# A two-block attention kernel on eight cores: the first output half of the middle tensor in a 512-column and two 256-column parts, its group average placed inside the next block

### What does this kernel compute?

```python
# block 1 (group norm with 32 groups)
xn  = group_norm(x, gn_w, gn_b)
q, k, v = split(einsum('oc,bcn->bon', qkv_w, xn))        # 8 heads of 32
att = einsum('bhdn,bhen->bhde', softmax(k, over n), v)
out = einsum('bhde,bhdn->bhen', att, q)
y   = x + einsum('oc,bcn->bon', proj_w, out) + proj_b
# block 2 (group norm with 8 groups of 32 channels)
yn  = group_norm(y, gn1_w, gn1_b)
q, k, v = split(einsum('bcn,oc->bon', yn, w_qkv))
ctx = einsum('bhdn,bhen->bhde', softmax(k, over d), v)
out = einsum('bhde,bhdn->bhen', ctx, softmax(q, over n))
out = einsum('bcn,oc->bon', out, w_out) + b_out
return y + group_norm(out, gn2_w, gn2_b)
```

### What does the change do?

The block y (0,1) is made in two parts of 256 columns, each with its own six matmuls, in two PSUM banks (bank 1, and bank 4, for which TensorE waits until `m` of half 1 has been read). The statistics of half 0 are four bn_stats of 256 columns instead of two of 512, and three copies to `ys` take the place of two. The group average of half 0 stands in the middle of y (1,0), after four of its six matmuls, instead of behind it. The copy of `attq` for half 0 is in two pieces of 128 columns, each with its own count, and the product with the projection waits for the piece it needs. The first key and value tile of half 0, `kv(0, 0, 0)`, stands between the two chunks of the queries' `yn_lo` matmuls instead of behind them, and the group average of half 1 now comes behind `kv(0, 1, 0)`.

```diff
--- before.py
+++ after.py
@@ -128,6 +128,7 @@
         sum_scratch = sb("sum_scratch", [P, 2, BANK])
         o_cross = sb("o_cross", [P, 2])
         gn_raw = sb("gn_raw", [P, 3, CH, NJ, 6])
+        gn_raw_first = sb("gn_raw_first", [P, 4, 6])
         gn_aggr = sb("gn_aggr", [P, 3, CH, 2])
         gn_chan = sb("gn_chan", [P, 3, CH, 3])
         gn_shift = sb("gn_shift", [P, 3, CH])
@@ -148,6 +149,8 @@
         m_ps = lambda oh, c: psum[:, 6 - 2 * oh + c, 0:P]
         y_bias_ps = lambda oh: psum[:, 7, oh:oh + 1]
         y_bank = k0_bank
+        Y_LATE = [psum[:, 1, 0:BANK // 2], psum[:, 4, 0:BANK // 2]]
+        Y_COPIES, FIRST_COPIES, FIRST_STATS = 5, 3, 4
 
 
         q1_bank = lambda h, j: psum[:, 4 + 2 * h + j, :]
@@ -394,10 +397,10 @@
 
             def m(h, oh):
 
-                pe.wait_ge(attq_ready[h], 1)
-                if (h, oh) == (0, 0):
-                    pe.wait_ge(p0_loaded, 16)
                 for c in range(CH):
+                    pe.wait_ge(attq_ready[h], c + 1 if h == 0 else 1)
+                    if (h, oh, c) == (0, 0, 0):
+                        pe.wait_ge(p0_loaded, 16)
                     mm = pe.matmul(m_ps(oh, c), lhsT=attq[:, h, tile(c)], rhs=p0[:, h, tile(oh)], start=h == 0, stop=h == CH - 1)
                     if h == CH - 1:
                         mm.then_inc(m_mm, 1)
@@ -428,6 +431,18 @@
                                    start=first and c == h, stop=last and c != h)
                 return mm
 
+            def y_late(q):
+
+                cols = (lower, upper)[q]
+                if q == 1:
+                    pe.wait_ge(m_lo_ready, 2 * CH)
+                    pe.wait_ge(m_raw_ready, CH)
+                for m_part, x_part in ((m_hi, x_hi), (m_hi, x_lo), (m_lo, x_hi)):
+                    for c in range(CH):
+                        mm = pe.matmul(Y_LATE[q], lhsT=m_part[:, c, tile(0)], rhs=x_part[:, c, cols],
+                                       start=m_part is m_hi and x_part is x_hi and c == 0, stop=m_part is m_lo and c == CH - 1)
+                mm.then_inc(y_mm, 1)
+
             def y_block(h, j):
                 y(h, j, m_hi, x_hi, True, False)
                 y(h, j, m_hi, x_lo, False, False)
@@ -441,10 +456,13 @@
                 mm.then_inc(y_bias_mm, 1)
 
             y_block(0, 0)
-            y_block(0, 1)
+            y_late(0)
+            y_late(1)
             y_offset(0)
-            y_block(1, 0)
+            y(1, 0, m_hi, x_hi, True, False)
+            y(1, 0, m_hi, x_lo, False, False)
             group_average(Y, 0)
+            y(1, 0, m_lo, x_hi, False, True).then_inc(y_mm, 1)
             y_block(1, 1)
             y_offset(1)
 
@@ -463,6 +481,9 @@
                             pe.matmul(q1_bank(h, j), lhsT=w[:, 0, Q_COL + h * P:Q_COL + (h + 1) * P], rhs=yn_hi[:, 0, chunk(j)],
                                       start=w is w1_hi, stop=False)
                 for j in range(NJ):
+                    if j == NJ - 1:
+                        pe.wait_ge(y_ready, 1)
+                        kv(0, 0, 0)
                     pe.wait_ge(yn_lo_ready[0][j], 1)
                     for h in range(CH):
                         pe.matmul(q1_bank(h, j), lhsT=w1_hi[:, 0, Q_COL + h * P:Q_COL + (h + 1) * P], rhs=yn_lo[:, 0, chunk(j)],
@@ -517,10 +538,10 @@
 
             q1_first_half()
 
-            pe.wait_ge(y_ready, CH * NJ)
-            kv(0, 0, 0)
+            pe.wait_ge(y_ready, Y_COPIES)
+            kv(0, 1, 0)
             group_average(Y, 1)
-            for t in range(1, NT - 2):
+            for t in range(2, NT - 2):
                 kv(0, t, 0)
 
             pe.wait_ge(gn_ready[Y][1], 2)
@@ -592,15 +613,19 @@
 
                 return y_bias[:, c:c + 1] if s == Y else col(V_BO, c)
 
+            def parts(s, c):
+
+                return FIRST_STATS if (s, c) == (Y, 0) else NJ
+
             def moment_steps(s, c):
 
-                return NJ + 1 + (s != X) + ((s, c) != (X, 0))
+                return parts(s, c) + 1 + (s != X) + ((s, c) != (X, 0))
 
             def moments(s, c):
 
                 mean, square, neg = (gn_chan[:, s, c, n:n + 1] for n in (MEAN, SQUARE, NEG_MEAN))
                 raw, var = (mean, square) if s == X else (gn_aggr[:, s, c, 0:1], gn_aggr[:, s, c, 1:2])
-                dve.wait_ge(gn_stats[s][c], NJ + 1)
+                dve.wait_ge(gn_stats[s][c], parts(s, c) + 1)
                 if s == Y:
                     dve.wait_ge(y_bias_ready, c + 1)
                 if s != X:
@@ -717,7 +742,8 @@
             for h in range(CH):
                 attention_out(h)
             dve.wait_ge(attq_mm, 1)
-            dve.tensor_copy(attq[:, 0, :], attq_ps(0)).then_inc(attq_ready[0], 1)
+            for c in range(CH):
+                dve.tensor_copy(attq[:, 0, tile(c)], attq_ps(0)[:, tile(c)]).then_inc(attq_ready[0], 1)
 
             def m_diagonal(oh):
 
@@ -743,9 +769,13 @@
                 m_diagonal(oh)
                 m_low(oh)
 
-            def y_statistics(h, j):
-                dve.wait_ge(y_mm, h * NJ + j + 1)
-                statistics(Y, h, j, y_bank(h, j))
+            def first_statistics(p, src):
+                dve.wait_ge(y_mm, max(p, 1))
+                dve.bn_stats(gn_raw_first[:, p, :], src).then_inc(gn_stats[Y][0], 1)
+
+            def y_statistics(j):
+                dve.wait_ge(y_mm, 3 + j + 1)
+                statistics(Y, 1, j, y_bank(1, j))
 
             def y_low(c, j):
                 low_part(c, j, yn_lo, yn, yn_ready, yn_hi, yn_hi_ready, yn_lo_ready)
@@ -755,24 +785,25 @@
                 dve.wait_ge(y_bias_mm, h + 1)
                 dve.tensor_tensor(y_bias[:, h:h + 1], y_bias_ps(h), col(V_B0, h), ALU.add).then_inc(y_bias_ready, 1)
 
-            for j in range(NJ):
-                y_statistics(0, j)
+            for p, src in enumerate((y_bank(0, 0)[:, 0:BANK // 2], y_bank(0, 0)[:, BANK // 2:], Y_LATE[0], Y_LATE[1])):
+                first_statistics(p, src)
             y_bias_out(0)
-            aggregate(Y, 0)
+            dve.wait_ge(gn_stats[Y][0], FIRST_STATS)
+            dve.bn_aggr(gn_aggr[:, Y, 0, :], gn_raw_first[:, :, :]).then_inc(gn_stats[Y][0], 1)
             moments(Y, 0)
             group_variance(Y, 0)
-            y_statistics(1, 0)
+            y_statistics(0)
             affine(Y, 0)
-            normalise(Y, 0, 0, yn_hi, ys, yn_hi_ready, copied=NJ)
+            normalise(Y, 0, 0, yn_hi, ys, yn_hi_ready, copied=FIRST_COPIES)
             normalise(Y, 0, 0, yn, ys, yn_ready)
             y_bias_out(1)
             y_low(0, 0)
-            y_statistics(1, 1)
+            y_statistics(1)
             aggregate(Y, 1)
             moments(Y, 1)
             group_variance(Y, 1)
             affine(Y, 1)
-            normalise(Y, 1, 0, yn_hi, ys, yn_hi_ready, copied=CH * NJ)
+            normalise(Y, 1, 0, yn_hi, ys, yn_hi_ready, copied=Y_COPIES)
             normalise(Y, 1, 0, yn, ys, yn_ready)
             for j in range(NJ):
                 y_low(1, j)
@@ -953,11 +984,12 @@
                 act.wait_ge(gn_stats[Y][h], j + 1)
                 act.activation(ys[:, h, chunk(j)], y_bank(h, j), ACT.Copy).then_inc(y_ready, 1)
 
-            for j in range(NJ):
-                y_out(0, j)
+            for stats, cols, src in ((2, chunk(0), y_bank(0, 0)), (3, lower, Y_LATE[0]), (4, upper, Y_LATE[1])):
+                act.wait_ge(gn_stats[Y][0], stats)
+                act.activation(ys[:, 0, cols], src, ACT.Copy).then_inc(y_ready, 1)
             y_out(1, 0)
             for c in range(CH):
-                normalise(Y, c, 1, yn_hi, ys, yn_hi_ready, copied=NJ * (c + 1))
+                normalise(Y, c, 1, yn_hi, ys, yn_hi_ready, copied=(FIRST_COPIES, Y_COPIES)[c])
                 normalise(Y, c, 1, yn, ys, yn_ready)
                 if c == 0:
                     y_out(1, 1)
@@ -1096,7 +1128,7 @@
 
             pool.wait_ge(out_base_ready, 1)
             pool.wait_ge(yn_lo_ready[1][1], 1)
-            pool.wait_ge(y_ready, CH * NJ)
+            pool.wait_ge(y_ready, Y_COPIES)
             for j in range(NJ):
                 y_base(0, j)
             by_head = lambda a: a.rearrange("p t (h d) -> p t h d", d=D)
```

### Where does the old version spend its time?

How to read it: one execution, slowest core, us unless ns; L and a number is a source line. 1 busy time by engine, 2 the same in 40 slices (tenths; PEclk the granted TensorE clock), 3 DMA queues, 4 the chain that set the end, 5 groups by cost and what they waited for, 6 DMA issues and landing times.

```text
span 72.4 us, 1634 instructions; the slowest of 8 cores (70.5 to 72.4 us)
## 1 busy us (share of the span) xinstructions
PE 61.5 (85%) x635; PEld 51.6 (71%) x635; DVE 47.4 (65%) x129; ACT 32.3 (45%) x62; POOL 29.4 (41%) x48
## 2 busy tenths in 40 slices
PE   0793999999999999999999999999999899985000
PEld 0790878998799976988876997999997456764000
DVE  0036699464983322777798294899998993598920
ACT  3333071050697902454193080199976712079500
POOL 5451306278100396000307304928975598004200
PEclk9999999999999999999999999999999999998555
DMA  0969999300000000000000000000000000000393
GB/s 0 277 45 240 267 403 366 145 0 0 9 0 0 0 9 0 0 5 0 0 9 0 0 0 0 0 0 0 0 9 0 5 0 9 0 0 0 127 345 108
DMA packets 2167, 4.30 MB, mean 59 GB/s; under 512 B 368, under 2 KB 368, under 8 KB 2160
## 3 DMA queue, kind: packets, MB, share of 16 engines
q1 hardware_dynamic: 1872, 3.93, 18.6%
q10 hardware_dynamic: 288, 0.27, 1.2%
HBM read 3.15 MB, written 1.05 MB: 58 GB/s over the span
## 4 chain that ended last, share of the span: by engine, by line
PE 71%; DVE 10%; DMA 7%; ACT 4%; issue 1%; DVEq 1%; POOL 1%; SPq 1%
PE psum L487 16%; PE psum L259 9%; PE psum L306 8%; DMA xs<-x 7%; PE psum L427 6%; PE psum L371 5%; PE psum L508 4%; DVE gn_raw L584 4%; PE psum L463 3%; PE psum L401 3%; PE psum L256 3%; ACT psum L1019 3%; PE psum L476 3%; PE psum L378 3%; PE psum L336 2%; PE psum L512 2%
## 5 line engine op out<-in xcount | busy, mean ns | idle before, releaser
L1048 POOL TENSOR_TENSOR gn_rstd<-gn_var,half_neg 128x1 f32<-128x1 f32 x6 | 3.3, 557 | 18.0 <-DVE gn_var L620 13.3
L487 PE MATMUL psum<-w_hi,yn_hi 128*128 128x256 f32 x32 | 9.2, 288 | 0.0
L487 PE MATMUL psum<-w_lo,yn_hi 128*128 128x256 f32 x32 | 9.0, 282 | 0.0
L487 PE MATMUL psum<-w_hi,yn_lo 128*128 128x256 f32 x32 | 9.0, 280 | 0.0
L1095 POOL TENSOR_SCALAR xs<-ys,out_base 128x512 f32<-128x512 f32 x4 | 6.8, 1697 | 2.7 <-issue 2.7
L1085 POOL TENSOR_TENSOR w_lo<-w,w_hi 128x768 fp32r<-128x768 f32 x2 | 3.6, 1826 | 6.3 <-ACT w_hi L931 6.3
L584 DVE BATCH_NORM_STATS2 gn_raw<-xs 128x6 f32<-128x512 f32 x4 | 2.7, 687 | 5.3 <-DMA xs<-x 5.3
L487 PEld LDWEIGHTS psum<-w_hi,yn_hi 128*128 128x128 f32 x32 | 6.0, 187 | 0.1
L487 PEld LDWEIGHTS psum<-w_hi,yn_lo 128*128 128x128 f32 x32 | 6.1, 190 | 0.0
L487 PEld LDWEIGHTS psum<-w_lo,yn_hi 128*128 128x128 f32 x32 | 6.0, 188 | 0.1
L584 DVE BATCH_NORM_STATS2 gn_raw<-psum 128x6 f32<-128x512 f32 x7 | 4.9, 695 | 1.5 <-PE psum L512 0.8
(11 more groups left out here) (162 smaller groups left out, 174.8 us busy)
## 6 DMA issues: line engine op xcount, KB each, us to landing
xs<-x SPq DMA_DIRECT2D x4, 256.0 KB, 5.8
w<-w_qkv SPq DMA_DIRECT2D x1, 768.0 KB, 8.9
out<-result SPq DMA_DIRECT2D x3, 256.0 KB, 2.6
w<-w_kv SPq DMA_DIRECT2D x2, 256.0 KB, 7.1
w0q<-w_q SPq DMA_DIRECT2D x1, 256.0 KB, 7.7
p<-w_proj SPq DMA_DIRECT2D x1, 256.0 KB, 7.9
wo<-w_out SPq DMA_DIRECT2D x1, 256.0 KB, 8.9
out<-result ACTq DMA_DIRECT2D x1, 256.0 KB, 3.0
```

The lines of the kernel that those rows point to most:

```text
L487: mm = pe.matmul(kv_bank(g, t), lhsT=y_part[:, c, tile(t)], rhs=w_part[:, c, g * KV:(g + 1) * KV], start=c == 0 and t % 2 == 0 and y_part ...
L1048: pool.tensor_tensor(gn_rstd[:, s, c:c + 1], gn_var[:, s, c:c + 1], half_neg[:, :], ALU.pow).then_inc(gn_rstd_ready[s][c], 1)
```

### How long did it take before?

| what | value |
|---|---|
| time, median of 3 runs | 74.77 us (74.24 to 78.64) |
| profiled execution, its own time | 74.31 us |
| span of its slowest core (core 3) | 72.4 us |
| spans of the eight cores | 70.5 to 72.4 us |
| PE busy, share of the span | 61.5 us, 85% |
| DVE busy | 47.4 us, 65% |
| ACT busy | 32.3 us, 45% |
| POOL busy | 29.4 us, 41% |
| PE share of the chain that ended last | 71% |

### What happened to the run time?

The edit saved 0.68% of the run time.

The changed kernel takes 74.12 us (median of 20 runs, 73.46 to 78.13) against 74.69 us before (median of 20). The ratio is 0.9932 with a 95% interval of 0.9903 to 0.9961: 0.5 us less, with 0.3 to 0.7 us inside the interval. The ratio is taken over runs in which no die was slowed, so it is not exactly the quotient of the two medians. The profiled execution has a span of 72.3 us on its slowest core, core 7; before it was 72.4 us on core 3. The two spans can't be subtracted: on core 7 the rows of x came 0.7 us later, as the chains of waits show at their first DMA piece (5.40 us against 4.72 us before), and that is no part of the change.

What follows compares the result with a forecast made beforehand. The prediction took TensorE to bound the kernel where the change acts; -0.15 - 0.2 - 0.3 + 0.1 gave about -0.55 us, from near 74.5 to 74.0 us, range 73.2 to 75.0.

Steps and rivals of the forecast that it cites:

- The bound: Where the change acts TensorE is busy throughout, so earlier statistics gain only its few holes between 27 and 40 us.
- The split copy of attq: Before the projection: the 0.42 us copy holds TensorE back; half of it suffices for the first matmul, 0.15 us less.
- The tile in the hole: At the queries' yn_lo loads: a 0.36 us key/value tile fills the 0.48 us wait, of which about 0.3 us is lost.
- yn_lo come earlier: At the queries' wait for GpSimd: yn_lo also comes earlier, beside the tile that fills the wait; no separate size given.
- The step that failed: Before the first query matmul: earlier yn_hi closes the 0.17 us idle of TensorE's loads, gaining 0.15 to 0.2 us.
- the shorter bn_stats: Half 0's last bn_stats: 0.4 us instead of 0.70; with the group average earlier, yn_hi comes 0.25 to 0.35 us earlier.
- The cost inside y (1,0): The group average inside y (1,0) may find its moments not ready and hold TensorE for 0.1 us.
- y (0,1) in parts of 256 columns: Making y (0,1) from 256-column matmuls of 0.12 us each costs 1.44 instead of 1.42 us.

### Why was the prediction right in time, and wrong in one of its steps?

The forecast was 74.0 us, 0.55 us less than before, within 2%; measured were 74.12 us and a ratio of 0.9932 (0.9903 to 0.9961), 0.5 us less. The main cause is two changes in TensorE's order of work and what it waits for. The first key/value tile, put between the two chunks of the queries' yn_lo matmuls, fills a hole in which TensorE's weight loads had waited 0.48 us for GpSimd's yn_lo (the low part of the second block's input): alone it took 0.27 us out of the 17.91 us from the projection to the key/value tiles behind the queries. The copy of attq in two pieces lets the projection start 0.13 us earlier. The two without the rest gave a ratio of 0.9927 (0.9865 to 0.9990), the whole gain. The third part, y (0,1) in two parts with its statistics and the average moved, alone took 0.08 us more in that stretch, with a ratio of 1.0049 (0.9995 to 1.0103); beside the two others it took 0.05 us more (17.69 us with all three, 17.65 without it).

- **The bound.** Said: TensorE bounds this part, so earlier statistics are worth only its holes, and what is gained there reaches the end. Right up to the last output matmul: from the queries' second half to it the kernels before and after take the same 20.97 us. Behind it the cores differ by more than the gain.
- **The split copy of attq, 0.15 us forecast.** Measured 0.13 us: from the start of the copy to the first projection matmul 0.345 us instead of 0.480. With this part alone all stretches behind it stayed as they were, at 17.91 us.
- **The tile in the hole, 0.3 us forecast.** Measured 0.27 us: from the first yn_lo matmul to the queries' second half 4.07 us instead of 4.34. The hole was 0.32 us wide (up to the second group average TensorE took 1.60 us, and with a tile of 0.355 us more it takes 1.63). Some 0.05 us of it goes again behind that average, where six tiles take 2.44 us and seven took 2.74: the scale and offset of half 1, with one tile fewer to hide them, end at 41.99 us, and the next load of the tiles that wait for them comes at 42.05 (core 7 of the changed kernel). The prediction also had yn_lo come earlier for the earlier statistics; it did not, and the tile did not need it: on the kernel before, the tile alone left no wait.
- **The step that failed: the y part would close the hole in front of the queries, 0.15 to 0.2 us, for 0.1 us of wait.** The sum counted it as a net gain of 0.1 us, and it cost 0.08 us alone and 0.05 us with the rest of the change. The hole was closed, from 0.59 to 0.36 us between half 1's bias and the first query matmul, but not as forecast. yn_hi came no earlier: it starts 6.40 us behind the first matmul of y, before 6.37. TensorE came later. It takes 3.33 us for y (1,0), the average and y (1,1) where it took 3.11, and 2.98 us for y (0,0) and y (0,1) where it took 2.91.
- **Why yn_hi came no earlier.** The prediction took the shorter bn_stats, 0.43 us on 256 columns instead of 0.70 on 512, and the earlier place of the average, and added them up to 0.25 to 0.35 us. Three things took it away. The last part of y (0,1) is ready 0.09 us later in the stream, and the bias and the aggregate, now over four sets, still come behind it: the last moment is ready only 0.13 us earlier, 4.43 us behind the first matmul of y instead of 4.56. Then TensorE reaches the average, now behind only four matmuls, before that moment is there, and waits. Last, VectorE has bn_stats of y (1,0) ahead of the scale, and that block ends later because the average stands inside it. With the scale put ahead of bn_stats it came 0.2 us earlier, so this last link is shown and not only argued; and even then the first query matmul did not move, 3.69 us behind the first of y (1,0), since TensorE had lost the time already. With the average put back behind all six matmuls instead, TensorE lost no time in y (1,0), but waited 0.16 us for yn_hi, and the first query matmul came at 3.70 us: the average's place only moved the wait.
- **The cost inside y (1,0), 0.1 us forecast, measured 0.22.** The weight loads of the average wait 0.39 us, of which about 0.12 us delay the matmul itself (it stands 1.13 us behind the first of y (1,0); four matmuls and the 0.07 us that the start of the block costs before give 1.01). The rest, about 0.11 us, comes behind it: the next matmul of y starts 0.25 us behind the average's (34.27, 34.52), before 0.14 us (34.48, 34.62). Before, the average's first load began 0.13 us ahead of its matmul; after, both begin at 34.27. The Trainium skill, "TensorE: Matmul & The Clock Gate", section "Step-by-step: what each phase is for", has the next weights pulled ahead and loaded while the running matmul streams. The trace of the kernel before agrees, with its 0.13 us; where the wait held the load and the matmul together, that overlap was not there. That the lost overlap is the whole 0.11 us is read from these rows, the first three before (core 3), the last two after (core 7):

```profile
34.35 0.32 PEld L247 LDWEIGHTS psum<-gn_chan,avg_yo 128*128 128x128 f32 x2
34.48 0.28 PE L247 MATMUL psum<-gn_chan,avg_yo 128*128 128x3 f32 x2
...
34.62 0.71 PE L427 MATMUL psum<-x_hi,m_hi 128*128 128x512 f32 x2
```

```profile
34.27 0.38 PE L250 MATMUL psum<-gn_chan,avg_yo 128*128 128x3 f32 x2
...
34.52 0.71 PE L430 MATMUL psum<-x_hi,m_lo 128*128 128x512 f32 x2
```

- **y (0,1) in parts of 256 columns, 0.02 us forecast (and left out of the sum), measured 0.07.** The second part may write bank 4 only when `m` has been copied from it; that copy on ScalarE ran from 31.45 to 31.84 us, and TensorE's next weight load came at 31.95 where its pace of 0.12 us would have had it at 31.89. From the first of y to the bias of half 0 the four kernels with the two parts took 2.98 us and the four without 2.91, so the 0.07 us are shown; that the wait for bank 4 makes most of it is read from these rows (core 7, after) and was not tried apart:

```profile
31.45 0.39 ACT L976 ACTIVATE m_raw<-psum 128x256 f32<-128x256 f32 x1 [0.42 <-DVE m_lo L762]
...
31.65 0.30 PEld L442 LDWEIGHTS psum<-x_hi,m_lo 128*128 128x128 f32 x2
...
31.95 0.30 PEld L442 LDWEIGHTS psum<-x_hi,m_hi 128*128 128x128 f32 x2
```

- **Why the size came out nevertheless.** The two terms with firm rows behind them (0.15 and 0.3 us) were each within 0.04 us, and they are most of the sum. The failed step had been put at a net gain of only 0.1 us. That the timed 0.5 us lies so near the forecast 0.55 is in part luck: the traces sum to 0.35 us, and the time's interval of 0.3 to 0.7 us can't tell the two apart. The stated range, 73.2 to 75.0 us, would also have held no gain at all.

### What carries over to other kernels?

Where one engine is the bound, look in the timeline for the loads that wait, and put independent work of the same engine there: a 0.36 us tile moved by one place gave 0.27 us, with nothing else made faster. Before a result is made earlier for such an engine, follow its whole way: the consumer's place in program order, and every instruction that stands ahead on the engine that makes it. An early place in a bound engine's stream is a wait if the input is not yet there, and it costs more than the delay of the waiting matmul (0.22 us against 0.12 here), since its own weight load is no longer hidden. And when a gain is a few tenths of a microsecond, compare stretches between instructions on all cores, not spans: the time could not tell 0.27 us from nothing here.

### What did the runs show of the hardware?

- bn_stats from PSUM took 0.43 us on 256 columns and 0.70 us on 512: 0.27 us for 256 columns more, which leaves about 0.16 us for each instruction at either size. One instruction halved costs that once more, and the last piece is not half as long. The Trainium skill, "VectorE: DVE Perf Modes", section "The TRN2 errata — SBUF-src ops pay a fixed extra latency per instruction", states for VectorE from PSUM to SBUF 120 cycles at 0.96 GHz plus one for each element. By that table the estimate is 0.39 and 0.66 us; the trace is 0.04 us above it at both sizes.
- Data from DRAM comes at very different times on the cores: in the profile after, VectorE's second bn_stats of x, which waits for the second chunk, started at 4.49 us on one core and at 6.65 us on another. The metric is the slowest core, so this alone is several times the effect of the change.
- A small VectorE add with two operands in SBUF took 0.65 us where it ran beside GpSimd's subtraction for yn_lo, and 0.16 us for half 0, where GpSimd was idle. It ended at 39.46 us, GpSimd's at 39.45. With the scale put first, VectorE's 0.69 us subtraction fell into GpSimd's, and GpSimd's took 1.80 us instead of 1.29. The Trainium skill, "GPSIMD Engine Reference", section "Specifications", has GpSimd's SBUF interfaces shared with VectorE, with contention when a VectorE instruction has two SBUF inputs. Both VectorE instructions here have two, and these rows agree. The first two lines are from the timeline after, the last two from that of the kernel with the scale first:

```profile
38.16 1.29 POOL L1121 TENSOR_TENSOR yn_lo<-yn,yn_hi 128x512 fp32r<-128x512 f32 x1 [2.52 <-ACT yn L927]
...
38.81 0.65 DVE L632 TENSOR_TENSOR gn_chan<-gn_aggr,y_bias 128x1 f32<-128x1 f32 x1
```

```profile
37.74 0.69 DVE L674 TENSOR_TENSOR yn_lo<-yn,yn_hi 128x512 fp32r<-128x512 f32 x1
37.77 1.80 POOL L1121 TENSOR_TENSOR yn_lo<-yn,yn_hi 128x512 fp32r<-128x512 f32 x1 [2.03 <-ACT yn L927]
```
